# Six products of the high probabilities move from before turn 2 to behind the scores of tile 7

### What does this kernel compute?

```python
q = rope(jnp.einsum('bim,mhd->bhid', x, wq))
k = rope(jnp.einsum('bim,mhd->bhid', x, wk))
v = jnp.einsum('bim,mhd->bhid', x, wv)
s = jnp.einsum('bhid,bhjd->bhij', q, k) / D_HEAD
s = s - INFTY_APPROX * mask          # mask: i < j
p = jax.nn.softmax(s, axis=-1)
o = jnp.einsum('bhij,bhjd->bhid', p, v)
y = jnp.einsum('bhid,hdm->bim', o, wo)
x = layernorm(x + y)                 # the expert layer follows
```

### Which lines change?

The call `weigh_high(before, (2, 3))`, six matmuls (three of 256 and three of 128 columns), moves within TensorE's step. It stood behind the projection of q and ahead of turns 2 and 5a; it now stands behind the scores s7 and ahead of turns 3 and 10. Nothing else changes.

```diff
                 project_q(after, 1)
                 free_slot(exped[3], before)
                 project_q(after, 0)
-                weigh_high(before, (2, 3))
...
                 turn("2", before, ("4a", before))
                 turn("5a", before, ("7a", before))
...
                 scores("s4", head)
                 if after.live():
                     pe.wait_ge(raw_made[0], after.made() * 2)
                     pe.wait_ge(cos_made[0], after.made() * 2)
                 scores("s7", head)
+                weigh_high(before, (2, 3))
                 turn("3", before, ("2", before))
                 turn("10", before, ("5a", before))
                 free_slot(exped[4], head)
                 scores("s6", head)
```

### What did one profiled run look like?

One profiled execution on the slowest core, in us unless ns is written; L12 is line 12 of the kernel. 1 busy time (PEld: TensorE's weight loads), 2 busy tenths in 40 slices (PEclk: granted clock), 3 DMA queues, 4 the chain that ended last, 5 costly groups with the idle time before them and its releaser, 6 DMA issues. The chain is left out here.

```text
span 1728.1 us, 33704 instructions
## 1 busy us (share of the span) xinstructions
PE 1659.1 (96%) x10524; PEld 1481.3 (86%) x10524; DVE 1474.4 (85%) x3009; ACT 1224.8 (71%) x2425; POOL 1127.5 (65%) x684
## 2 busy tenths in 40 slices
PE   5999999999999999999999999999999997999996
PEld 4888888888888888888888888888888886899886
DVE  4889998898899998988999989898988986777764
ACT  3777777777777777777777777777777763655663
POOL 4666666765666666655666566657666655677875
PEclk9999999999999999999999999999999999999998
DMA  5222332232222322232223222322232323132211
GB/s 146 74 75 74 86 87 73 75 86 76 64 77 76 99 64 78 77 85 75 74 74 98 74 74 74 99 74 74 75 86 75 86 84 88 44 95 65 60 40 46
DMA packets 76522, 134.27 MB, mean 78 GB/s; under 512 B 19264, under 2 KB 45888, under 8 KB 76352
## 3 DMA queue, kind: packets, MB, share of 16 engines
q1 hardware_dynamic: 74880, 130.10, 28.0%
q10 hardware_dynamic: 1472, 2.10, 0.4%
HBM read 56.36 MB, written 8.70 MB: 38 GB/s over the span
## 5 line engine op out<-in xcount | busy, mean ns | idle before, releaser
L498 ACT ACTIVATE probs<-ps_slot,neg_max 128x640 f32<-128x640 f32 (+7 forms) x512 | 378.6, 741 | 178.9 <-DVE neg_max L616 178.5
L616 DVE CUSTOM_DVE_ANT_0 ps_slot<-ps_slot,causal 128x640 f32<-128x640 f32 (+7 forms) x512 | 386.0, 763 | 43.8 <-PE ps_slot L57 40.4
L844 PE MATMUL ps_turn<-ident,probs 128*128 128x128 f32 x2304 | 329.6, 276 | 16.9 <-DVE x_t L677 6.3
L431 POOL TENSOR_TENSOR q<-rot_q,q 128x1024 fp32r<-128x1024 f32 x64 | 154.1, 2408 | 242.4 <-ACT q L526 242.4
L844 PEld LDWEIGHTS ps_turn<-ident,probs 128*128 128x128 f32 x2304 | 258.7, 141 | 49.5 <-DVE x_t L677 8.0
L55 PE MATMUL ps_slot<-k,q 128*128 128x512 f32 (+4 forms) x768 | 278.5, 363 | 1.3 <-DVE rot_q L635 0.5
L57 PE MATMUL ps_slot<-k,q 128*128 128x512 f32 (+4 forms) x768 | 263.5, 343 | 0.0
L56 PE MATMUL ps_slot<-k,q 128*128 128x512 f32 (+4 forms) x768 | 262.5, 342 | 0.0
L431 POOL TENSOR_TENSOR k<-rot_k,k 128x1024 fp32r<-128x1024 f32 x64 | 153.6, 2400 | 119.3 <-ACT k L526 119.3
L423 POOL TENSOR_TENSOR swapped_k<-swapped_k,rope 128x1024 f32<-128x1024 f32 x64 | 154.0, 2407 | 61.6 <-DMA swapped_k<-unrot_k 61.6
L651 DVE TENSOR_TENSOR pt_split<-ps_turn,pt_split 128x512 fp32r<-128x512 f32 x256 | 174.6, 682 | 2.6 <-ACT pt_split L543 0.7
(11 more groups left out here) (168 smaller groups left out, 4331.8 us busy)
## 6 DMA issues: line engine op xcount, KB each, us to landing
swapped_k<-unrot_k SPq DMA_DIRECT2D x128, 256.0 KB, 3.4
swapped_q<-unrot_q SPq DMA_DIRECT2D x128, 256.0 KB, 3.7
inv_b<-inv_rows SPq DMA_DIRECT2D x64, 512.0 KB, 4.3
x_rows<-in_L_attn_x SPq DMA_DIRECT2D x8, 512.0 KB, 5.2
y_t<-y_sum SPq DMA_DIRECT2D x8, 512.0 KB, 5.0
x_rows<-y_t SPq DMA_DIRECT2D x8, 512.0 KB, 3.8
unrot_q<-in_L_attn_x SPq DMA_DIRECT2D x8, 512.0 KB, 5.0
row_b<-r_rows SPq DMA_DIRECT2D x16, 256.0 KB, 3.7
```

The costliest lines, as they stand in the source:

```text
L431: pool.tensor_tensor(out[:, 1, :], rot[which][:, :], f32(out[:, 0, :]), ALU.subtract)\
L498: act.activation(probs_tile(t), score_tile(name, head, i), ACT.Exp, scale=-1.0, bias=neg_max[:, head.par, t:t + 1], accum_out=sums[:, head ...
L616: dve.tensor_tensor_reduce(tile, tile, causal[:, T - WIDTH[t]:T], -1.0, UNSEEN, ALU.add, ALU.min, neg_max[:, head.par, t:t + 1]).then_inc( ...
L844: last = pe.transpose(bank[:, at:at + P], probs_tile(t)[:, j * P:(j + 1) * P], ident[:, :])
```

### How long did it take before?

| what | value |
|---|---|
| time, median of 3 | 1732.75 us (1732.51 to 1732.89) |
| the profiled execution: its own time, its span | 1729.91 us, 1728.1 us |
| granted TensorE clock, mean | 0.992 |
| PE busy | 1659.1 us, 96% |
| DVE busy | 1474.4 us, 85% |
| ACT busy | 1224.8 us, 71% |
| POOL busy | 1127.5 us, 65% |
| L616 DVE masked row maximum, all forms | 386.0 us in 512, 43.8 us idle before |
| L651 DVE low split of 128x512 | 174.6 us in 256, 682 ns each |

### Did it help?

The edit hardly moved the run time (-0.17%).

| | before | after |
|---|---|---|
| time, median of 14 runs each | 1732.55 us | 1729.06 us |
| ratio after to before, 95% interval | | 0.9983 (0.9976 to 0.9990) |
| profiled execution: own time, span | 1729.91, 1728.1 us | 1730.76, 1729.0 us |
| PE busy | 1659.1 us | 1657.1 us |
| DVE busy | 1474.4 us | 1478.3 us |

The kernel is faster by 0.17%, 1.7 to 4.2 us of 1732.55. They can be taken apart, though. A step is counted here from one projection of k to the next. Up to the first step that begins behind 150 us the trace after is 0.6 us later (161.08 against 160.49). The 56 steps that begin between 150 and 1450 us add up to 1219.36 us before and 1216.54 us after, 2.8 us less.

A forecast was written before the change was run, and what follows sets the result against it. TensorE was taken to bound the kernel. Relief less the new wait, net 0.06 to 0.13 us a head over about 62 heads, gave 4 to 8 us at best; 5.5 us off made 1727.2 us, range 1722 to 1735 us.

The forecast's parts named there:

- the two waits that it named: TensorE: 0.13 us at turns 3 and 10 should vanish; a new one before tile 7's scores costs 0 to 0.07 us.
- The new one: Tile 7's scores, coming earlier, need the second cosine product, which does not move: 0 to 0.07 us a head lost.
- The extra 0.13 us is a short wait ... it should vanish.: Turns 3 and 10 take 0.84 us, turns 2 and 5a 0.71; the difference is a wait that earlier tile 4 scores remove.
- That costs 0 to 0.07 us a head: Tile 7's scores, due at 824.21, follow the cosine product ending 824.07, with some 0.1 us for signal and weight load.
- About 62 heads.: Number of heads by which the net gain of 0.06 to 0.13 us a head was multiplied: 4 to 8 us.
- Turn 5a and s4 have more room.: Coming earlier on TensorE, these two were claimed to have more room than tile 7's scores; no size given.
- The feed-forward part is untouched.: The feed-forward part of the kernel was claimed to be untouched by the move; no size given.
- The prediction's two terms: Relief of 0.13 us at turns 3 and 10, against 0 to 0.07 us a head lost at tile 7's scores.
- The worst case that it named,: Tile 7's scores 0.2 us late per head, no relief: 12 us, near 1745 us; slower by over 0.2% had chance 0.16.

### Why was the prediction right, and where its sum was off?

The change moved six matmuls, 0.64 us, from ahead of two groups of transposes and the scores of tiles 4 and 7 to behind those scores. The prediction was 1727.2 us, 5.5 us below before; measured were 1729.06 us and a ratio of 0.9983 (0.9976 to 0.9990), about 3 us. The direction and the two waits that it named were right. The new one was priced at about half of what it cost, at most, and the steps in which the gain shows were counted too high.

**The main cause.** Two short waits of TensorE traded places. Tile 4's scores come 0.64 us earlier, so VectorE no longer idles 0.39 us before their row maximum, and what follows it on VectorE and ScalarE is done before TensorE asks for it. The wait in the next transposes (turns 3 and 10) goes: 0.15 us a step, from 0.833 us before to 0.683 us in a kernel with the six products between the scores of tiles 4 and 7, which has the transposes behind the same neighbour and no wait. Tile 6's scores behind them fall by 0.02 us more. Tile 7's scores come 0.64 us earlier too and now meet the second cosine product of q, which was not moved: the two tiles' scores rose from 2.342 to 2.468 us, 0.126 us lost. The waits alone thus leave about 0.05 us a step. The whole is 0.07 us in the mean of the steps that load no x, and 2.8 us in the sum of 56 steps (1219.36 to 1216.54).

Two other places for the products show it. With the same products put ahead of tile 4's scores, behind the turns, the relief was gone and the kernel took 1732.47 us (before 1732.72). With only the three smaller products moved behind tile 7, both tiles' scores came 0.28 us earlier instead of 0.64: relief without the new wait, 2.344 us for the scores and 0.709 for the turns, and the kernel took 1726.52 us.

**"The extra 0.13 us is a short wait ... it should vanish."** Right, and a little small. The prediction took turns 2 and 5a, 0.71 us, as the measure of seven transposes without a wait. But seven transposes take 0.71 us behind the products of 128 columns (before the change, and in both orders that have them there) and 0.68 us behind a run of 512 columns. Turns 3 and 10 stood behind 512 columns, so their wait was 0.15 us. With the change the two groups of transposes swap neighbours: turns 2 and 5a gain 0.03 us, and turns 3 and 10 give 0.02 us back. The weight loads of the trace before show both suspected waits at work, the one for the low split of turn 5a and the one for tile 4's slot: the load for turn 10 starts at 826.70, the low split of turn 5a ends at 825.96 + 0.69 = 826.65; the load for tile 6's scores (s6) starts at 827.07, the exponential of tile 4 with its sum ends at 826.83 + 0.19 = 827.02.

TensorE's weight loads of the kernel before, the first of turn 10 and the first of s6:

```profile
826.70 0.14 PEld L844 LDWEIGHTS ps_turn<-ident,probs 128*128 128x128 f32 x1
...
827.07 0.19 PEld L55 LDWEIGHTS ps_slot<-k,q 128*128 128x128 f32 x1
```

VectorE's and ScalarE's last records ahead of them:

```profile
825.96 0.69 DVE L651 TENSOR_TENSOR pt_split<-ps_turn,pt_split 128x512 fp32r<-128x512 f32 x1
```

```profile
826.83 0.19 ACT L498 ACTIVATION_READ_ACCUMULATOR probs<-ps_slot,neg_max 128x1 f32 x1
```

**"That costs 0 to 0.07 us a head" for tile 7's scores: the step that failed.** It cost 0.126. The place and the time were read rightly (cosine product due at 824.07, the scores at 824.21 in the times of the trace before), but only the wait was priced, not the restart. The estimate of 0.1 us for the signal and the weight load measured 0.15: in the changed kernel the first weight load of tile 7's scores starts at 823.11, 0.12 us behind the end of the cosine product, and its matmul 0.03 us behind the load. The scores start 0.04 us late by that (tile 4's group rose from 0.955 to 0.998 us). Then the next matmul follows after 0.31 us instead of 0.23, and tile 7's group takes 0.083 us more. With time to spare, in the kernel with three products on each side, that load starts 0.14 us ahead of its matmul and nothing is lost.

The changed kernel's weight loads there (the last of tile 4's scores, the first two of tile 7's):

```profile
822.83 0.19 PEld L57 LDWEIGHTS ps_slot<-k,q 128*128 128x128 f32 x1
823.11 0.19 PEld L55 LDWEIGHTS ps_slot<-k,q 128*128 128x128 f32 x1
823.22 0.19 PEld L56 LDWEIGHTS ps_slot<-k,q 128*128 128x128 f32 x1
```

The same loads with three products on each side:

```profile
822.02 0.19 PEld L57 LDWEIGHTS ps_slot<-k,q 128*128 128x128 f32 x1
822.17 0.19 PEld L55 LDWEIGHTS ps_slot<-k,q 128*128 128x128 f32 x1
822.32 0.19 PEld L56 LDWEIGHTS ps_slot<-k,q 128*128 128x128 f32 x1
```

The Trainium skill, "TensorE: Matmul & The Clock Gate" (Step-by-step: what each phase is for), says that TensorE pulls weight loads ahead of matmuls still under way; both sets of loads agree, 0.14 us ahead where nothing is waited for, 0.03 us where the load itself waits. The Trainium skill's page "Perfetto Trace Analysis" (Summary: the profiler window per engine type) puts the propagation of a semaphore outside the recorded span of an instruction; the 0.05 and 0.12 us between a recorded end and the load that it released fit that.

**"About 62 heads."** Too many. Of the 56 steps that begin between 150 and 1450 us, 8 are long (23.9 to 25.5 us): 6 load x, and 2 stop for over 2 us in their transposes. 8 more take 21.4 to 21.8 us. The 40 others went from 21.30 to 21.24 us in the mean, 2.4 of the 2.8 us. The 8 long ones went from 194.5 to 194.0 us in all, and the steps between 21.4 and 21.8 us, again 8, from 172.8 to 173.0. With three products on each side it was much the same: 40 steps under 21.4 us add up to 5.9 us less, and the 16 others to 0.6 us more.

The 8 slower steps are held by another chain. Their excess stands ahead of the transposes of turn 6b, which wait for VectorE's low split of turn 4b. This split stands behind VectorE's sum for k, 3.31 to 3.45 us in these steps of the trace before, and in the three slowest that sum itself waits for a product of GpSimd. In one of these three the split ends 14.00 us into the step before the change and after it, so what TensorE wins it spends waiting: the step takes 21.77 and 21.78 us. The sum for k on VectorE and the transposes on TensorE in that step, before and then after:

```profile
192.25 3.33 DVE L643 TENSOR_TENSOR rot_k<-rot_k,swapped_k 128x1024 f32<-128x1024 f32 x1 [0.27 <-POOL swapped_k L423]
```

```profile
195.84 0.55 PE L844 MATMUL ps_turn<-ident,probs 128*128 128x128 f32 x3 [0.29 <-DVE pt_high L651]
```

```profile
192.79 3.33 DVE L643 TENSOR_TENSOR rot_k<-rot_k,swapped_k 128x1024 f32<-128x1024 f32 x1 [0.41 <-POOL swapped_k L423]
```

```profile
196.38 0.55 PE L844 MATMUL ps_turn<-ident,probs 128*128 128x128 f32 x3 [0.38 <-DVE pt_high L651]
```

TensorE's waits from 200 to 1400 us, the row of those low splits, before and then after the change (total us, times, longest):

```profile
PE ps_turn L844 <- DVE pt_high L651: 1.4, 7, 0.3
```

```profile
PE ps_turn L844 <- DVE pt_high L651: 2.2, 10, 0.4
```

No run changed that chain, so its share is read from the traces only.

**"Turn 5a and s4 have more room."** Right: turns 2 and 5a take 0.68 us, and tile 4's scores start straight behind them.

**"The feed-forward part is untouched."** Its time is (288.0 and 288.3 us in the two traces), but the end of the attention ahead of it took 60.3 us in the trace before and 63.1 in the trace after, with a granted clock of 1.00 and 0.94. In these two executions that takes back all the 2.8 us that the steps won. The medians of 14 runs differ by 3.5 us all the same. Why the clock differs there is open.

**What luck had in it.** The prediction's two terms came out at 0.17 us won (with tile 6's scores) and 0.126 us lost. A relief of 0.13 us, as it was read, less the real cost would have left next to nothing: the sign held because the relief was larger than its reading. Another 0.02 us a step, at the scores of tiles 3 and 2 (s32), is not explained; the second run of the changed kernel shows 0.015 us there and the three other placements 0.003 to 0.006.

**The worst case that it named,** tile 7's scores missing the cosine product by 0.2 us while the 0.13 us was no wait, did not happen in either half.

### What carries over to other kernels?

When a block of work moves within an engine that never idles, price every consumer that becomes earlier by it against its producer's end, and take the smallest slack as the limit of how far to move: here 0.28 us of advance gave all of the relief (1726.5 us), and 0.64 us gave about half of that gain back (1729.1 us). Where an engine comes just too early for its input, it pays the restart as well as the wait; here that was 0.08 us on top of 0.04 us. Measure a wait against the same group behind the same neighbour: behind another one the 0.15 us here read as 0.13. Count the steps in which the gain can show, from their own times, before multiplying by the number of steps.

### What did the runs show of the hardware?

- Waits of this size don't show as TensorE's idle time. The modelled end of one matmul overlaps the start of the next, so waits of 0.04 to 0.15 us in 40 of 56 steps appear nowhere in the table of waits. The distance between starts shows them, and so do the starts of the weight loads.
- The neighbour of a group has a price. Seven transposes took 0.68 us behind matmuls of 512 columns and 0.71 us behind the products of 128 columns, in every kernel and place where they had no wait. s4 and s7 took 2.34 us together and 2.40 us in the mean (0.966 + 1.434) when six products of other shapes stood between them, without a wait. The first product of 512 columns behind a transpose is followed by the next after 0.32 us where an unbroken run has 0.23, and after 0.34 us where it waited too (827.08 to 827.42 before the change).
- From the recorded end on VectorE or ScalarE to the weight load that it released it took 0.05 us for the low split and the exponential, and 0.12 us for the cosine product, the same within 0.002 us in 40 steps for the exponential (before) and for the cosine product (after).
- The granted clock near the end of the attention (1380 to 1440 us) was 1.00 in the traces of the two kernels with the late s4, 0.94 in three traces with s4 0.64 us earlier, and 0.97 with s4 0.28 us earlier. The stretch from the last full step to the feed-forward part took 59.6 and 60.3 us where the clock stayed at 2.4 GHz, 61.5 where it fell once to 1.2 GHz, and 63.1 in the three where it fell twice. These are single executions, and the cause is open.
